# Local attention of a four-part kernel: a third buffer of distances, later gathers, and the division of the weights on ScalarE instead of GpSimd

**Profiler page.** How to read it: one execution, slowest core, us unless ns; L and a number is a source line. 1 busy time by engine, 2 the same in 40 slices (tenths; PEclk the granted TensorE clock), 3 DMA queues, 4 the chain that set the end, 5 groups by cost and what they waited for, 6 DMA issues and landing times. The chain is left out here.

```text
span 1170.2 us, 17172 instructions
## 1 busy us (share of the span) xinstructions
PE 826.7 (71%) x6027; PEld 408.1 (35%) x6027; DVE 816.7 (70%) x2741; ACT 674.6 (58%) x1075; POOL 247.9 (21%) x147
## 2 busy tenths in 40 slices
PE   2755667767765168889899989997775666664574
PEld 1212232323223012222222226555654454543354
DVE  6789999999998343432323324544898788997897
ACT  6584545555446357899999993323664444442331
POOL 3136967576640000000000000001030010101000
PEclk7876998989897579999999999998997777775787
DMA  5000000000002652010000000000000000000000
GB/s 208 0 1 0 1 1 0 1 0 1 0 1 55 100 114 43 1 29 1 1 1 1 2 1 1 1 1 1 2 2 1 3 1 2 2 2 1 1 10 27
DMA packets 14120, 18.11 MB, mean 15 GB/s; under 512 B 1118, under 2 KB 12830, under 8 KB 13774
## 3 DMA queue, kind: packets, MB, share of 16 engines
q1 hardware_dynamic: 14030, 16.97, 6.3%
HBM read 12.47 MB, written 4.49 MB: 14 GB/s over the span
## 5 line engine op out<-in xcount | busy, mean ns | idle before, releaser
L1150 ACT ACTIVATE arena<-ps 128x1024 f32<-128x1024 f32 (+3 forms) x320 | 261.2, 921 | 33.3 <-PE ps L1199 29.3
L811 POOL TENSOR_TENSOR arena<-arena 128x1024 f32<-128x1024 f32 x64 | 152.1, 2377 | 81.8 <-DVE arena L454 61.6
L1199 PE MATMUL ps<-arena 128*32 128x512 f32 (+3 forms) x1280 | 154.2, 554 | 16.1 <-DVE arena L1003 11.9
L454 DVE TENSOR_TENSOR_SCAN arena<-ps,arena 128x512 f32<-128x512 f32 x128 | 155.0, 1252 | 0.5 <-ACT ps L567 0.4
L745 PE MATMUL ps<-arena,pack 128*128 128x512 f32 x256 | 129.6, 630 | 2.7 <-DVE arena L461 2.7
L1178 PE MATMUL ps<-arena 51*128 51x512 bf16 (+3 forms) x640 | 101.9, 359 | 38.4 <-ACT arena L1150 21.1
L1003 DVE TENSOR_TENSOR arena<-arena 128x256 f32<-128x256 f32 x128 | 52.2, 424 | 93.3 <-ACT arena L1150 80.5
L567 ACT ACTIVATE ps<-arena 128x512 f32<-128x512 f32 x128 | 87.0, 689 | 42.0 <-DVE arena L454 41.7
L732 PE MATMUL ps<-arena 96*128 96x512 bf16 x128 | 42.2, 412 | 93.6 <-DVE arena L461 82.2
L553 ACT ACTIVATE arena<-ps 128x512 f32<-128x512 f32 x64 | 38.2, 597 | 79.6 <-PE ps L732 79.6
L1178 PEld LDWEIGHTS ps<-arena 51*128 51x128 bf16 x640 | 25.9, 94 | 161.3 <-ACT arena L1150 140.0
(11 more groups left out here) (300 smaller groups left out, 1590.7 us busy)
## 6 DMA issues: line engine op xcount, KB each, us to landing
arena<-k_parts_dram SPq DMA_DIRECT2D x48, 64.0 KB
arena<-q_parts_dram SPq DMA_DIRECT2D x48, 64.0 KB
pack<-in_pack_dram SPq DMA_DIRECT2D x1, 1600.0 KB, 9.8
q_parts_dram<-arena SPq DMA_DIRECT2D x4, 384.0 KB, 4.5
k_parts_dram<-arena SPq DMA_DIRECT2D x4, 384.0 KB, 10.3
pack<-in_pack_dram SPq DMA_DIRECT2D x1, 1238.5 KB, 12.3
out_dram<-x SPq DMA_DIRECT2D x4, 256.0 KB, 2.3
pack<-in_pack_dram SPq DMA_DIRECT2D x1, 833.5 KB, 4.8
```

The source lines that it names most:

```text
L454: v.tensor_tensor_scan(states[:, it % 2, hf, :], bank(DECAY_BANK + hf), inflow[:, it % 2, hf * TC:(hf + 1) * TC], first, ALU.mult, ALU.add ...
L811: g.tensor_tensor(inflow[:, it % 2, :].rearrange("p (a t) -> p a t", a=2), du[:, :, c * TC:(c + 1) * TC], b_wide[:, it % 2, :].unsqueeze(1 ...
L1150: s.activation(probs[:, k % 4, :, q0:CH], b[:, :, q0:CH], ACT.Exp, scale=HD ** -0.5)\
L1199: i = pe.matmul(ps[32 * hh:32 * hh + VW, ACC_BANK * 512 + q0:(ACC_BANK + 1) * 512], vp[:, kt, at:at + VW], probs[:, (2 * n + hh // 2) % 4, ...
```

**Timings so far.**

- median of 3 runs: 1171.92 us (1170.76 to 1173.87)
- profiled execution: its own time, its span: 1172.01 us, 1170.2 us
- busy in the span: TensorE, VectorE, ScalarE, GpSimd: 71%, 70%, 58%, 21%
- 800 to 1095 us (local attention, 295 us): the same: 190.95, 250.54, 143.29, 39.68 us
- ScalarE's `w_T` copy, L1759, x32: busy, mean, idle before: 18.8 us, 588 ns, 53.4 us, released by TensorE
- ScalarE's distance copy, L1718, x32: the same: 15.7 us, 490 ns, 76.8 us, released by TensorE
- GpSimd's multiply of the weights, L1657, x8: duration: 2.75 to 2.76 us
- TensorE waited for GpSimd's L1657: twice, 7.2 us (matmul) and 7.5 us (weight load)

**Reference program.**

```python
q = relu(einsum('btd,nde->btne', x, encoder_query))
v = relu(einsum('btd,nde->btne', x, encoder_value))
for h in range(NH):                                     # 8 heads of 16
    diff = q_h[:, idx, :] - q_h[:, :, None, :]          # idx: the 64 latest positions
    dist = sqrt((diff * diff * metric[:, h][:, None, None, :]).sum(-1) + 1e-08)
    neg, loc = top_k(-where(mask, dist, inf), 32)
    infl = exp(neg)
    infl = infl / (infl.sum(-1, keepdims=True) + 1e-08)
    context = einsum('btk,btkd->btd', infl, v_h[batch_ix, topi])
    outs.append(q_h * (context + gate * 0.1 * (qhat @ (U[h] @ V[h]))))
y = stack(outs, axis=2).reshape(B, T, -1) @ decoder
```

**Change tried.**

- The distances and the weights are held in three buffers instead of two; ScalarE and TensorE do the contexts of batch b and then the distances of batch b + 3. The distances of batch 2 are made ahead of the loop.
- The weights are divided by ScalarE, in 16 instructions of 128x96 a batch, in its loop just ahead of the `w_T` copies. GpSimd's multiply is gone. VectorE's reciprocal of batch b waits until the 16 of batch b - 1 are done.
- VectorE gathers batch b - 2 inside its choice of batch b, behind the first of four groups. The last two gathers stand behind the loop, with the quantised input of chunk 2 between them.
- The norm step of batch 0 moves from behind group 0 to behind group 1.

```diff
@@ -1489,15 +1489,16 @@
         q_T = D.take([TP])
         q_sq = D.take([TP])
         scaled = D.take([2, NH1, BATCH])
-        near = D.take([2, 16, WK])
-        weight_odd = D.take([16, WK])
+        near = D.take([3, 16, WK])
+        weight_more = D.take([2, 16 * WK])
         key_norm = D.take([2, P])
         query_norm = D.take([4, 2 * WK])
         sums = D.take([2, NCH])
         scratch3 = packs[3]
         left = packs[0][:, 2 + 384:2 + 384 + 16 * FOLD].rearrange("p (a b) -> p a b", a=16)
         left_all = scratch3[:, 2560:2560 + EXACT * WK].rearrange("p (a b) -> p a b", a=EXACT)
-        weight = (scratch3[:, 0:16 * WK].rearrange("p (a b) -> p a b", a=16), weight_odd)
+        weight = [a.rearrange("p (a b) -> p a b", a=16)
+                  for a in (scratch3[:, 0:16 * WK], weight_more[:, 0, :], weight_more[:, 1, :])]
         w_T = scratch3[:, 1536:1536 + 1024].rearrange("p (a b) -> p a b", a=2)
         ctx_T = hn[:, :, :].rearrange("p t c -> p (t c)")
         heb_T = h[:, :, :].rearrange("p t c -> p (t c)")
@@ -1555,7 +1556,7 @@
                     v.tensor_scalar(scaled[:, b, k, :], q_T[:, PAD + b * BATCH:PAD + (b + 1) * BATCH],
                                     hsel_2m[:, k:k + 1], None, ALU.mult).then_inc(sem("first_scaled"), 1)
             for b in range(NBT):
-                nb = near[:, b % 2, :, :]
+                nb = near[:, b % 3, :, :]
                 exact = EXACT if b == 0 else 0
 
                 def fold(g):
@@ -1590,7 +1591,9 @@
                             removed[i % 4] = counts["taken"]
                         if n == 12 and g < 3:
                             fold(g + 1)
-                    if b == 0 and g == 0:
+                    if g == 0 and b >= 2:
+                        gather(v, chain, b - 2)
+                    if b == 0 and g == 1:
                         v.wait_ge(sem("q_norm_ready"), NCH)
                         norms = ps[:, NORM_BANK * 512:NORM_BANK * 512 + T]
                         v.tensor_scalar(ctx_T[:, :], norms, 0.01, None, ALU.max).then_inc(sem("q_norm_held"), 1)
@@ -1600,7 +1603,7 @@
                 v.wait_ge(sem("top8_ready"), 64 * (b + 1))
                 v.wait_ge(sem("closeness_ready"), b + 1)
                 for i in range(16):
-                    o = weight[b % 2][:, i, :]
+                    o = weight[b % 3][:, i, :]
                     if i < exact:
                         v.scalar_tensor_tensor(o, left_all[:, i, :], 0.5 * GONE, o, ALU.is_lt, ALU.mult,
                                                accum_out=w_sum[:, i:i + 1]).then_inc(sem("tile_summed"), 1)
@@ -1610,22 +1613,17 @@
                 v.wait_ge(sem("tile_summed"), 16 * (b + 1))
                 chain(v.tensor_scalar(w_sum[:, :], w_sum[:, :], 1e-8, None, ALU.add))
                 if b > 0:
-                    v.wait_ge(sem("weights_ready"), b)
+                    v.wait_ge(sem("weights_ready"), 16 * b)
                 v.reciprocal(w_inv[:, :], w_sum[:, :]).then_inc(sem("sums_ready"), 1)
                 window_out(v, chain, b)
-            for b in range(NBT, NBT + 2):
-                window_out(v, chain, b)
+            gather(v, chain, NBT - 2)
+            fp4_input(v, chain, NCH - 2)
+            gather(v, chain, NBT - 1)
+            window_out(v, chain, NBT + 1)
 
         def window_out(v, chain, b):
 
-
             c = (b - 4) // 2
-            if 1 <= b <= NBT:
-                gather(v, chain, b - 1)
-            if b % 2 == 0 and 0 <= c + 1 < NCH:
-                part = ctx_T[:, (c + 1) * CH:(c + 2) * CH]
-                v.tensor_tensor(part, part, q_T[:, PAD + (c + 1) * CH:PAD + (c + 2) * CH], ALU.mult)\
-                    .then_inc(sem("sparse_ready"), 1)
             if b % 2 == 0 and 0 <= c < NCH:
                 fp4_input(v, chain, c)
             c = (b - 3) // 2
@@ -1651,14 +1649,8 @@
             g.tensor_tensor(heb_T[:, :], heb_T[:, :], ctx_T[:, :], ALU.mult).then_inc(sem("heb_scaled"), 1)
             g.wait_ge(sem("heb_scaled"), 1)
             g.tensor_tensor(heb_T[:, :], heb_T[:, :], q_T[:, PAD:TP], ALU.mult).then_inc(sem("heb_in_ready"), 1)
-            for b in range(NBT):
-                nb = weight[b % 2][:, :, :]
-                g.wait_ge(sem("sums_ready"), b + 1)
-                g.tensor_tensor(nb, nb, w_inv[:, :].unsqueeze(2).to_broadcast([P, 16, WK]), ALU.mult)\
-                    .then_inc(sem("weights_ready"), 1)
-                if b >= 3 and b % 2 == 1:
-                    rstd_pool(g, (b - 3) // 2)
-            rstd_pool(g, NCH - 1)
+            for c in range(NCH):
+                rstd_pool(g, c)
 
         def gather(v, chain, b):
 
@@ -1671,6 +1663,11 @@
                 v.scalar_tensor_tensor(dst, src[:, :, j, :], w("parity", j, j + 1), dst, ALU.mult, ALU.add)\
                     .then_inc(sem("contexts_used"), 1)
                 v.wait_ge(sem("contexts_used"), 2 * b + j + 1)
+            c = b // 2
+            if b % 2 == 1:
+                part = ctx_T[:, c * CH:(c + 1) * CH]
+                v.tensor_tensor(part, part, q_T[:, PAD + c * CH:PAD + (c + 1) * CH], ALU.mult)\
+                    .then_inc(sem("sparse_ready"), 1)
 
         def window_scalar(s, chain):
             s.wait_ge(sem("pack4_loaded"), 16)
@@ -1711,55 +1708,61 @@
             def copy_near(b):
                 for g in range(4):
                     s.wait_ge(sem("near_made"), 4 * b + g + 1)
-                    if b >= 2:
-                        s.wait_ge(sem("tile_summed"), 16 * (b - 1))
-                        s.wait_ge(sem("weights_turned"), 4 * (b - 2) + 4)
+                    if b >= 3:
+                        s.wait_ge(sem("tile_summed"), 16 * (b - 2))
+                        s.wait_ge(sem("weights_turned"), 4 * (b - 3) + 4)
                     tiles = slice(4 * g, 4 * g + 4)
-                    s.activation(near[:, b % 2, tiles, :].rearrange("p a b -> p (a b)"),
+                    s.activation(near[:, b % 3, tiles, :].rearrange("p a b -> p (a b)"),
                                  bank(g % 2, 4 * WK), ACT.Copy).then_inc(sem("near_copied"), 1)
-                    s.activation(weight[b % 2][:, tiles, :].rearrange("p a b -> p (a b)"),
+                    s.activation(weight[b % 3][:, tiles, :].rearrange("p a b -> p (a b)"),
                                  bank(g % 2, 4 * WK), ACT.Relu, scale=-1.0).then_inc(sem("gaps_copied"), 1)
 
             def closeness(b):
 
-                o = weight[b % 2][:, :, :].rearrange("p a b -> p (a b)")
+                o = weight[b % 3][:, :, :].rearrange("p a b -> p (a b)")
                 s.wait_ge(sem("gaps_copied"), 4 * (b + 1))
                 chain(s.activation(o, o, ACT.Sqrt, bias=eps8[:, :]))
                 s.activation(o, o, ACT.Exp, scale=-1.0).then_inc(sem("closeness_ready"), 1)
+
+            def scale_queries(b):
+
+                s.wait_ge(sem("near_made"), 4 * (b - 1))
+                for k in range(NH1):
+                    s.activation(scaled[:, b % 2, k, :], q_T[:, PAD + b * BATCH:PAD + (b + 1) * BATCH], ACT.Copy,
+                                 scale=hsel_2m[:, k:k + 1]).then_inc(sem("queries_scaled"), 1)
 
             copy_near(0)
             closeness(0)
             s.wait_ge(sem("q_norm_held"), 2)
             chain(s.activation(ctx_T[:, :], ctx_T[:, :], ACT.Ln))
             s.activation(ctx_T[:, :], ctx_T[:, :], ACT.Exp, scale=-0.5).then_inc(sem("q_norm_root"), 1)
+            scale_queries(2)
             copy_near(1)
             copy_values(range(FIRST_VALUES, NB // 4))
             closeness(1)
+            copy_near(2)
+            closeness(2)
 
             for c in range(NCH):
                 s.wait_ge(sem("heb_made"), c + 1)
                 i = s.activation(ctx_T[:, c * CH:(c + 1) * CH], bank(4 + c), ACT.Copy)
             i.then_inc(sem("heb_ready"), 1)
-
-            def scale_queries(b):
-
-                s.wait_ge(sem("near_made"), 4 * (b - 1))
-                for k in range(NH1):
-                    s.activation(scaled[:, b % 2, k, :], q_T[:, PAD + b * BATCH:PAD + (b + 1) * BATCH], ACT.Copy,
-                                 scale=hsel_2m[:, k:k + 1]).then_inc(sem("queries_scaled"), 1)
-
             for b in range(NBT):
-                if b + 2 < NBT:
-                    scale_queries(b + 2)
+                if b + 3 < NBT:
+                    scale_queries(b + 3)
+                s.wait_ge(sem("sums_ready"), b + 1)
+                for i in range(16):
+                    o = weight[b % 3][:, i, :]
+                    s.activation(o, o, ACT.Copy, scale=w_inv[:, i:i + 1]).then_inc(sem("weights_ready"), 1)
                 for g in range(4):
                     k = 4 * b + g
                     s.wait_ge(sem("weights_turned"), k + 1)
                     if k >= 2:
                         s.wait_ge(sem("contexts_made"), k - 1)
                     s.activation(w_T[0:WK, k % 2, :], bank(2 + k % 2)[0:WK, :], ACT.Copy).then_inc(sem("w_T_ready"), 1)
-                if b + 2 < NBT:
-                    copy_near(b + 2)
```

(13 more changed lines are left out.)

**Outcome.** New time over old: 1.0259, so slower.

| | before | after |
|---|---|---|
| median | 1172.89 us (4 runs, 1170.76 to 1176.17) | 1204.39 us (4 runs, 1200.20 to 1204.76) |
| profiled execution: its own time, its span | 1172.01, 1170.2 us | 1204.46, 1202.5 us |
| ratio | | 1.0259, 95% interval 1.0233 to 1.0284 |

The account below looks back on a forecast made before the run. ScalarE and TensorE together were taken to set the pace. 37 us late, minus 7.5, plus 2, minus 3 to 5 for gathers in waits gave about +27 us: 1198 us, range 1186 to 1209 us.

Parts of the forecast that it names:

- ScalarE and TensorE set the pace, VectorE waits: From 872.15 to 1025.66 us, ScalarE and TensorE in lockstep run five rounds of 30.7 us; VectorE waits 25.5 us.
- 16 divisions take 3.7 us, a round becomes 34.4 us: In each ScalarE round, the 16 added copies were estimated at 3.7 us, lengthening the round from 30.7 to 34.4 us.
- The first division at 898 us: Behind the longer prologue, the first division comes at 898 us; VectorE, ready for its second reciprocal at 877, stands 20 us.
- Chunk 1 is decoded at about 1046 us, 37 us late: Chunk 1 needs batch 4's contexts: 898 + 4 x 34.4 + 10, about 1046 us, so VectorE's step comes 37 us late.
- From there VectorE is full in both kernels: After decoded chunk 1, VectorE was claimed to be full both before and after the change.
- gathers that fall into waits: VectorE's gathers that land in waits were subtracted from the loss, at 3 to 5 us.
- The last wait of 7.5 us is filled, 2 us come back: Quantised input of chunk 2 fills VectorE's last 7.5 us wait; about 2 us return as a wait for the last decoding.
- The strongest way to the other side: ScalarE has more slack, the third buffer covers late divisions, VectorE loses most waits: about 1153 us; faster given 0.06.

**Why the prediction was right.**

The main cause: in this stage ScalarE, in lockstep with TensorE, is the engine that waits for VectorE in none of its rounds, and the change gave it 16 more instructions a batch. Its round went from 30.7 to 34.7 us. The division moved alone, with two buffers and the old order, made the kernel 27.5 us slower (ratio 1.0205, 1.0149 to 1.0261); moved back to GpSimd alone it took the changed kernel from 1204.4 to 1187.5 us. The second cause is the prologue, with the distances of batch 2 made ahead of the first contexts: together with the deeper order behind it, it was worth 14 us while GpSimd divides (1187.5 against 1173.3 us with distances two batches ahead as before). Alone they would add to about 42 us, together they cost 31.5 us. The timelines suggest why, though no run tested it by itself: with the old order VectorE waits for the contexts of nearly every batch, with the new one it hardly waits behind chunk 1, so that only the first division and four longer rounds count. And behind chunk 1 VectorE took 59.1 us to the last reciprocal where ScalarE divides and 63.6 us where GpSimd does, because GpSimd's multiply held it.

- Forecast: ScalarE and TensorE set the pace, VectorE waits. Right, and shown from the other side too: leaving 3.2 us of unrelated scaling of the queries out of each of five rounds made the changed kernel 18 us faster.
- Forecast: 16 divisions take 3.7 us, a round becomes 34.4 us. They took 4.2 to 4.3 us, and the round 34.7 us. The price was put between unscaled copies of 96 columns and scaled ones of 256; it was a little low. One division lasted 0.36 us, and back to back they started every 0.27 us, so 16 took 4.35 us. The Trainium skill, "ScalarE: Activation LUTs", section "What ACT_TABLE_LOAD costs", gives 186 ns plus 0.833 ns an element for an instruction with immediate operands and 93 ns more for each pointer operand, and says that instructions back to back overlap by about 93 ns. For 96 columns with a pointer scale that makes an estimate of 0.36 us for one and 4.35 us for 16, and the trace agrees with both.
- Forecast: The first division at 898 us, VectorE ready for its second reciprocal at 877 us, a wait of 20 us. The first 16 divisions ran from 894.6 to 899.0 us, VectorE was ready at 881.9 us and waited 17.2 us. VectorE was as late as before (its second reciprocal stood at 881.9 us there too). It no longer waited 4.3 us in the moved norm step, but its masks then met GpSimd's large multiply, and one of them stood for 4.6 us.
- Forecast: Chunk 1 is decoded at about 1046 us, 37 us late. It was used at 1048.1 us, where this step had begun at 1009.2 us before: 38.9 us late. That this came so near is in part luck: the first division started 3.4 us earlier than forecast, and what follows its start and the four rounds took 14.6 us instead of 10.
- Forecast: From there VectorE is full in both kernels; gathers that fall into waits give 3 to 5 us. VectorE was full, but for that very reason there was little to fall into: the kernel before waited for contexts only once in this stretch, 1.1 us, and the gain to the last reciprocal was 1.9 us (59.1 instead of 61.0 us). This term was mis-sized by about 2 us; with the 2 us of the step before it makes the difference between the 27 us forecast and the 31.5 us measured.
- Forecast: The last wait of 7.5 us is filled, 2 us come back. So it was: the wait shrank to 0.8 us and one of 2.2 us for the last decoding appeared. From the last reciprocal to the use of the last decoded chunk 5.4 us were gained; in the profiled execution 0.8 us of them were lost again behind it.
- The strongest way to the other side was that the third buffer covers the late divisions. It did not. A buffer lets an engine run ahead of one that is slower for a while; ScalarE was slower in every round. Waits for distances did vanish (8.4 us before, none of them after), but the contexts, which come out of the same round, were later by more.

The new waits for divisions, 32.0 us, looked like the cause and were not. With a second buffer for the inverted sums they were gone and the stretch from ScalarE's first round to the last reciprocal stayed at 215.7 us: the waits had moved to the gathers and the decoded chunks.

What stays open is the split of the 14 us between the prologue and the deeper order behind it, since only both together were undone. The timelines speak for the prologue: four rounds took 122.7 us with the deeper order and 122.1 us with the old one, but began 17.7 us later. The third buffer by itself was not tested either.

**What to carry to other kernels.**

Find the engine that waits only for the partner that waits for it: its round is the pace, and every microsecond put into it comes back once a round for as long as the others wait for it, however free it looks by its busy share (ScalarE was busy 143 of 295 us). A third buffer did not help against a slow round here, and filling it first delayed everything behind it. And the largest wait in the list is only a lead: ask which wait would end last if it were gone.

**What the runs showed of the hardware.**

VectorE was held by GpSimd's work on SBUF, for as long as the GpSimd instruction lasted. In the changed kernel a mask with both inputs in SBUF, and then the GpSimd multiply that held it:

```profile
851.16 4.58 DVE L1608 SCALAR_TENSOR_TENSOR pack<-pack 128x96 f32<-128x96 f32 x1
```

```profile
851.01 4.61 POOL L1651 TENSOR_TENSOR h<-h,arena 128x2048 f32<-128x2048 f32 x1
```

The mask otherwise takes 0.25 us; it ended 0.1 us after GpSimd's instruction. The Trainium skill, "SBUF — State Buffer", section "Who interferes with whom", says that a VectorE instruction with two SBUF inputs contends with a GpSimd one that reads SBUF, and one with at most one SBUF input outside the two-port modes does not. The traces agree. With GpSimd's division, the late gathers and distances two batches ahead, the multiply of PSUM by SBUF at 1009.29 us took 0.63 us, though GpSimd's multiply began at 1009.46 us, and the addition of two SBUF operands behind it took 2.80 us. In the kernel before the same multiply lay wholly inside GpSimd's (1009.23 us against 1008.45 to 1011.20 us) and took 0.69 us; the addition behind it took 1.79 us. This is the one thing that moving the division to ScalarE gave: in the changed kernel that addition took 0.69 us.
